# Order of the first loads and place of two waits in the attention block of a Trainium2 kernel

## The diff under test

In SyncE's program the twelve transfers of batch 0's second stack half move to the front of the block, ahead of `raw`, and `wo` moves behind the first stack half of batch 1. VectorE's conversion of the routing constants and its wait for their six loads move from ahead of the loop to the start of batch 1, and its wait for the count of 13 to the start of batch 2. TensorE's waits move likewise: that for `rows` and `near` to just ahead of batch 0, that for `wo` and the six loads to the start of batch 1, that for the count of 13 to the start of batch 2.

```diff
--- before.py
+++ after.py
@@ -640,13 +640,13 @@
                 sp.wait_ge(c["x1"].sem, c["x1"].value(n))
                 sp.dma_start(sc["x1"][n], x1[n % 2][:, :, :]).then_inc(c["x1_out"].sem, 16)
 
+            load_stacks(sp, sc, qs, ks, c["stack"], 0, 0, 1)
             for i, pair_ in enumerate(PE_PAIRS):
                 sp.dma_start(raw[i], sc["diag"][2 * pair_:2 * pair_ + 2, :, P - 1:P - 1 + NEAR_W].rearrange("h k j -> k h j")).then_inc(c["raw_in"], 16)
-            sp.dma_start(wo[:, :, :], a["wo"].rearrange("(c p) e -> p c e", p=P)).then_inc(c["once"], 16)
             values_in(0)
-            load_stacks(sp, sc, qs, ks, c["stack"], 0, 0, 1)
             maxima(0, 0)
             load_stacks(sp, sc, qs, ks, c["stack"], 1, 1, 0)
+            sp.dma_start(wo[:, :, :], a["wo"].rearrange("(c p) e -> p c e", p=P)).then_inc(c["once"], 16)
             for dst_, src in ((gate, a["gateT"].rearrange("(c p) e -> p c e", p=P)), (wsh, a["shared"]), (wsd, a["shared_dn"]),
                               (ebias, a["ebias"].to_broadcast([P, NE])),
                               (regions, a["regions"]), (before32, a["before"])):
@@ -922,12 +922,14 @@
                 if j == NH2 + 2:
                     split_max(0, 0)
                 row_max(0, j)
-            v.wait_ge(r["init"], 11)
-            v.wait_ge(r["once"], 6 * 16)
-            v.tensor_copy(before[:, :], before32[:, :]).then_inc(r["init"], 1)
-            v.tensor_scalar(carry[:, :], regions[:, :], 1.0, None, ALU.add).then_inc(r["init"], 1)
-            v.wait_ge(r["init"], 13)
             for n in range(B):
+                if n == 1:
+                    v.wait_ge(r["init"], 11)
+                    v.wait_ge(r["once"], 6 * 16)
+                    v.tensor_copy(before[:, :], before32[:, :]).then_inc(r["init"], 1)
+                    v.tensor_scalar(carry[:, :], regions[:, :], 1.0, None, ALU.add).then_inc(r["init"], 1)
+                if n == 2:
+                    v.wait_ge(r["init"], 13)
                 batch(n)
             tail()
 
@@ -1341,14 +1343,17 @@
 
             for j in range(NH2):
                 scores(0, j)
-            t.wait_ge(c["once"], 16)
-            t.wait_ge(c["rows"], 64)
-            t.wait_ge(c["near"], NEAR_DONE)
             maxima_back(0, 0, lambda: None)
             for j in range(NH2, NS - 4 * CATCH_UP):
                 scores(0, j)
-            t.wait_ge(r["init"], 13)
+            t.wait_ge(c["rows"], 64)
+            t.wait_ge(c["near"], NEAR_DONE)
             for n in range(B):
+                if n == 1:
+                    t.wait_ge(c["once"], 16)
+                    t.wait_ge(r["once"], 6 * 16)
+                if n == 2:
+                    t.wait_ge(r["init"], 13)
                 batch(n)
             tail()
```

## The computation

```python
q = (layernorm(x) @ Wq).reshape(B, S, H, D).transpose(0, 2, 1, 3)
kv = (ctx @ Wkv).reshape(B, K, 2, H, D)                      # k and v
scores = einsum('bhsd,bhkd->bhsk', q, k) + rel_bias[buckets].transpose(2, 0, 1)[None]
out = einsum('bhsk,bhkd->bshd', softmax(scores), v).reshape(B, S, E)
x = x + out @ Wo
# MoE on layernorm(x): sigmoid gate, 4 of 8 groups, 6 of 32 experts, weights normalised and scaled by 2.5
combine = zeros((T, E)).at[arange(T)[:, None], topk_idx].add(tw)
routed = sum over experts e of combine[:, e] * (silu(xf @ g_e.T) * (xf @ u_e.T)) @ down_e.T
x = x + routed + shared_expert(xf)
```

## Where the time went without the edit

| | |
|---|---|
| median of three runs | 1280.38 us (1279.89 to 1281.26) |
| the profiled execution's own time | 1281.8 us |
| its span | 1279.8 us |
| busy: PE, DVE, ACT, POOL | 1128.7, 803.5, 595.3, 655.8 us |
| mean granted TensorE clock | 0.948 of full speed |
| q1 (transfers issued by the engines) | 157.36 MB, 50.6% of 16 engines' span |

### Profiler output for the unedited kernel

The page is one execution under the profiler, slowest core; times in us unless marked ns, Lnnn a source line. Parts: engine busy times, 40 slices in busy tenths (PEclk is TensorE's granted clock), DMA queues, the critical chain, the costliest instruction groups (busy, mean ns, idle before and its releaser), DMA issues. The chain is left out here.

```text
span 1279.8 us, 23836 instructions
## 1 busy us (share of the span) xinstructions
PE 1128.7 (88%) x5707; PEld 663.0 (52%) x5708; DVE 803.5 (63%) x2054; ACT 595.3 (47%) x1471; POOL 655.8 (51%) x679
## 2 busy tenths in 40 slices
PE   4589565999999999999997999399999999999876
PEld 1355311344434343434343465288888788888632
DVE  4466265988898989898951444055555555555766
ACT  1345221667666666666676332144444444444300
POOL 0001020436268888888888776055555555555500
PEclk9889755999999999999999999699999999999989
DMA  6968986838284949484421775485555555555798
GB/s 150 174 217 272 255 106 96 99 56 116 45 119 117 164 115 162 122 154 120 107 106 63 316 315 191 139 308 174 171 162 169 171 168 165 167 169 169 259 359 341
DMA packets 121235, 219.07 MB, mean 171 GB/s; under 512 B 19577, under 2 KB 94928, under 8 KB 117988
## 3 DMA queue, kind: packets, MB, share of 16 engines
q1 hardware_dynamic: 96972, 157.36, 50.6%
q0 software_dynamic: 19968, 56.67, 12.3%
q10 hardware_dynamic: 4224, 4.19, 0.9%
HBM read 126.77 MB, written 95.56 MB: 174 GB/s over the span
## 5 line engine op out<-in xcount | busy, mean ns | idle before, releaser
L701 DVE TENSOR_REDUCE at_nm<-at_s 128x1 f32<-128x512 f32 x512 | 325.3, 680 | 82.9 <-PE at_s L1130 79.3
L941 ACT ACTIVATE at_pr<-at_st 128x512 f32<-128x512 f32 x512 | 283.4, 598 | 171.0 <-PE at_st L1144 147.8
L1465 POOL DMA_INDIRECT y<-ex_y,ex_wi x224 | 220.3, 983 | 193.3 <-issue 112.3
L1051 POOL TENSOR_TENSOR at_pr<-at_pr,weights 128x436 f32<-128x436 f32 (+1 forms) x192 | 214.4, 1121 | 143.9 <-ACT at_pr L941 141.6
L1557 PE MATMUL ex_up<-weights,ex_xT 128*128 x896 | 235.7, 386 | 5.6 <-issue 5.5
L1130 PE MATMUL at_s<-weights 96*128 96x512 bf16 x512 | 205.0, 406 | 37.6 <-PEq L242 15.0
L1071 POOL DMA_INDIRECT slots<-rt_rows,rt_slots x192 | 189.5, 987 | 57.6 <-issue 44.9
L1144 PE MATMUL at_st<-weights 111*128 111x512 bf16 x512 | 193.8, 386 | 14.3 <-DVE rt_carry L928 13.5
L1557 PEld LDWEIGHTS ex_up<-weights,ex_xT 128*128 128x128 f32 x896 | 168.2, 192 | 41.1 <-issue 19.9
L1486 ACT ACTIVATE ex_sg<-ex_up 128x128 f32<-128x128 f32 x224 | 62.1, 277 | 210.5 <-PE ex_up L1557 210.5
L1164 PE MATMUL at_o<-at_pr,at_vt 128*32 128x512 f32 x1024 | 136.7, 606 | 9.4 <-POOL at_pr L1051 9.4
(11 more groups left out here) (165 smaller groups left out, 1251.0 us busy)
## 6 DMA issues: line engine op xcount, KB each, us to landing
ex_x<-slots SPq DMA_DIRECT2D x224, 160.0 KB, 2.4
weights<-parts SPq DMA_DIRECT2D x192, 128.0 KB, 7.6
weights<-y SPq DMA_DIRECT2D x16, 1536.0 KB, 13.5
parts<-pr_parts SPq DMA_DIRECT2D x8, 1536.0 KB, 5.6
weights<-in_experts SPq DMA_DIRECT2D x8, 1536.0 KB, 22.1
slots<-rt_padrow SPq DMA_DIRECT2D x33, 160.0 KB, 1.8
pr_x<-in_x SPq DMA_DIRECT2D x8, 512.0 KB, 7.9
pr_cT<-in_ctxT SPq DMA_DIRECT2D x8, 512.0 KB, 8.1
```

Source lines behind the costliest of these rows:

```text
L701: v.reduce_max(nm[:, j:j + 1], sp_[j % 3][:, :], X, negate=True).then_inc(c["mx"].sem, 1)
L941: s.activation(pr[k % 4][:, j, :], st_[m % 3][:, :], ACT.Exp).then_inc(c["ex"].sem, 1)
L1051: g_.tensor_tensor(pr[k % 4][:, :, lo:hi], pr[k % 4][:, :, lo:hi], near[:, h_:h_ + 2, at:at + hi - lo], ALU.mult).then_inc(c["mul"].sem, 1)
L1465: g.indirect_dma_start(sc["y"], bass.IndirectOffsetOnAxis(ap=wi[u][:, 1:2].bitcast(U32), axis=0), y[u % YR][:, :], None, bounds_check=NY - ...
```

## Measured

Change in run time: -1.6%.

The changed kernel takes 1259.4 us (median of 4 runs, 1258.65 to 1260.95), the kernel before 1280.76 us on the same occasions (1279.89 to 1281.26). The ratio is 0.9836, with a 95% interval of 0.9818 to 0.9853: 21.4 us less.

The account below looks back on a forecast made before the run. Transfers were taken to set the pace ahead of batch 0, with 22.9 us of TensorE waits on the path; with tables ending near 193, batch 0 begins there instead of 212.1, 19 us less: 1261.4 us, range 1256.5 to 1268.

Parts of the forecast that it names:

- the wait for the routing constants: TensorE's idle time ahead of batch 0's first chunk, for the constants' conversion; claimed to go entirely, 13.5 us.
- the stack half would land near 180 us: Ahead of the second half of the score tiles: put first, transfers land near 180 us, leaving about 2 of 9.37 us.
- the two idle times are separate and add up: TensorE's waits ahead of batch 0, 9.37 us for the stack half and 13.52 us for the constants, together 22.9 us.
- the table chain: Ahead of batch 0: raw follows the stack, lands near 184 us, tables end near 193 after a 9.1 us chain.
- the tables and the score tiles would end within 1.5 us of each other: Just ahead of batch 0: tables end near 193 us, the second half's 16 score tiles near 191.5 us.
- transfers set the pace of the whole stretch: From the attention block's start at 158 us to batch 0's first chunk at 212.14 us, transfers set the pace.
- a shift ahead of the batches survives: Behind batch 0's start: a chain of compute-bound batches, so a shift (forecast 19 us) should survive to the end.
- The way to the other side: Later loads collide with batch 0; a stall eating all 19 us and 3 more gives 1283 us; slower given 0.02.

## Looking back

### Why the prediction was right

The main cause: TensorE's idle time ahead of batch 0 shrank, by 13.4 us where it had stood for the routing constants and by 7.4 us where it had stood for the second stack half (the twelve transfers with the second half of batch 0's q and k). Batch 0's first chunk begins at 191.09 us instead of 212.14 us, 21.05 us sooner, and the end of the span moves by 20.9 us, of a measured 21.4 us (1280.76 to 1259.4). The prediction was 1261.4 us with a range of 1256.5 to 1268.

- That the wait for the routing constants (13.52 us on TensorE) would go entirely: right; 0.16 us, for another reason, stands in its place. In the changed kernel no engine waits for the constants; they land near 205 us and are read at 253.54 us. With the moved waits alone, and the loads in the old order, batch 0 began at 196.46 us and the kernel took 1266.05 us, 12.7 us less than the kernel before on that chip (1278.71 us).
- That the stack half would land near 180 us, leaving 2 us of a 9.37 us wait: right. It came at 180.65 us and left 1.94 us. With the new order of the loads alone, and the conversion of the constants still ahead of batch 0, batch 0 began at 205.17 us and the kernel took 1272.95 us, 5.8 us less than the kernel before on that chip.
- That the two idle times are separate and add up: right in kind. Alone the parts move batch 0's start by 15.7 and 7.0 us, together by 21.05 us; the remainder of 1.7 us is inside the 2 us by which the stack's landing varied between two executions with the same order of loads.
- That the table chain (`raw`, the copies and the additions that make the position tables from it), moved behind the stack, would end last and take some of the gain back: right in kind, but its size was too large, and this is the term that missed. The prediction let raw land near 184 us, 4 us behind the stack, and batch 0 begin near 193. Raw landed at 181.88 us, 1.2 us behind the stack, since the slow rate did not last: the queue moved 114 GB/s from 160 to 178 us, with the stack in it, and 344 GB/s from 180 to 182 us. The chain then took 9.1 us as read from the kernel before (to 190.99 us). That is the 2 us between the forecast 1261.4 and the measured 1259.4.
- That the tables and the score tiles would end within 1.5 us of each other: right, they end within 0.2 us. The 16 score tiles were ready at 190.9 us, where the prediction had 191.5. A kernel with raw put back ahead of the stack began batch 0 3.75 us later (2.8 us counted from the start of the block), bound by the stack. One with the values ahead of raw began it 2.16 us later, bound by the tables. So this order of the queue stands close to where the two chains balance.
- That transfers set the pace of the whole stretch: only in part. Until 178 us VectorE did, with the maxima of the first half of the score tiles (19.2 us of work in both kernels), and no order of the loads could bring the second half forward past that. The forecast took account of it, by letting only 2 us of waiting stay.
- That a shift ahead of the batches survives: right. It is 21.07, 21.05 and 21.05 us at three landmarks between 208 and 309 us of the changed kernel, and 20.9 us at the end.
- The way to the other side, that the later loads collide with batch 0 and cost up to 22 us: did not come about. In the 208.5 us from just ahead of batch 0, TensorE's waits in both kernels agree to 0.1 us but for the one that went. Batch 1's first stack half, now issued from 185.5 us, left no wait on TensorE; its second half left 0.9 us, as before. The margin was small. The queue moved 114 GB/s from 192 to 200 us, 202 in the next microsecond and 366 in the one after, so this stack half had left it by about 201 us (an estimate from these rates). TensorE made batch 1's first score tile at 203.94 us, 12.9 us into batch 0, where the prediction had some 11.

Behind the table chain's place in the queue stands a rule of the Trainium skill: the page "DMA: Bandwidth & Descriptors", section "Queues, rings and completion order", says that on each DMA engine the descriptors are consumed in the order of the ring. This case agrees: whatever was issued behind the twelve stack transfers landed behind them, raw at 181.88 us though it was issued from 163.72, while with raw put back in front it landed at 172.61 us and the stack at 184.76. (The page speaks of the order in which descriptors are consumed; that the landings follow it is what these traces show.) The same page's "Rules for kernel authors" says to issue a transfer early and wait on its semaphore late; the moved waits are the second half of that rule, and the traces price it here at 13.5 us.

### What to carry to other kernels

Where several loads share one queue at the start of a stage, write down for each the time at which its first reader is ready and the length of the chain behind it, and order the queue by that; the time of the stage is then the later of the chains, and putting one load forward pays only until the next chain binds. A wait written ahead of a loop because its data are "constants" costs what the last of the loads takes, though the first reader may come much later: place it at the iteration that reads. Check that a later wait has really no earlier reader, and read the gain at the first instruction of the steady state, since a chain that is bound by computation carries it to the end. A shift of one or two microseconds can still be lost on the way: with raw put back in front, batch 0 began 3.75 us later and the traced execution ended 1.3 us later.

### What the runs showed of the hardware that was not expected

The same stack transfers, in the same place of the same queue, ended 2 us apart in two executions, on two chips: TensorE was set free at 188.34 us in the kernel before and at 186.38 us in the kernel with the moved waits alone, 30.1 and 28.4 us after the block's first load was issued. Whether the chip or the execution makes the difference is not shown.

TensorE's granted clock stayed at its lower level (1.2 GHz, shown as 0.50) through the stretch in which it made one score tile every 0.6 us. It rose to 2.4 GHz only after batch 0 had begun. Windows of the changed kernel (us, busy of PE, PEld, DVE, ACT and POOL, then granted clock, DMA share, GB/s):

```profile
160.00:178.00 18.00, 17.06 (x29) 2.91 (x28) 18.00 (x31) 0.00 (x0) 0.00 (x0) 0.50 1.12 114
...
193.00:195.00 2.00, 2.00 (x8) 0.90 (x7) 1.88 (x3) 0.28 (x2) 0.95 (x1) 0.50 1.15 118
195.00:197.00 2.00, 2.00 (x8) 1.00 (x7) 1.05 (x2) 1.07 (x2) 0.00 (x0) 0.56 1.13 116
197.00:199.00 2.00, 1.77 (x6) 0.30 (x4) 2.00 (x4) 1.13 (x2) 0.29 (x1) 1.00 1.16 118
```

From 160 to 178 us the busy column gives TensorE 17.06 of 18 us, at a clock of 0.50 throughout. At the low clock the same work looks busier: a score tile starting at 194.57 us takes TensorE 0.63 us, one starting at 197.39 us, behind the rise, 0.39 us. VectorE, busy for all 18 us, sets the pace. The moment of the rise follows from the mean of its window: 0.56 from 195 to 197 us, between the levels 0.50 and 1.00, puts it at 196.8 us, 5.7 us after batch 0's start. In the kernel before it also came 5.7 us after. With the moved waits alone, where TensorE went from the score tiles into batch 0 without a stop, it came 3.2 us after:

```profile
196.50:198.50 2.00, 2.00 (x6) 0.56 (x5) 1.98 (x5) 1.11 (x2) 0.00 (x0) 0.50 1.14 124
198.50:200.50 2.00, 2.00 (x11) 1.13 (x11) 2.00 (x4) 0.48 (x2) 0.96 (x1) 0.71 1.12 123
200.50:202.50 2.00, 1.89 (x10) 0.48 (x7) 1.97 (x4) 1.52 (x4) 0.00 (x0) 1.00 1.16 125
```

With raw put back in front of the stack, again without a stop, it came 3.4 us after batch 0's start (194.84 us):

```profile
194.80:196.80 2.00, 2.00 (x6) 0.51 (x4) 1.98 (x5) 1.04 (x2) 0.00 (x0) 0.50 1.15 115
196.80:198.80 2.00, 2.00 (x9) 1.08 (x9) 1.97 (x4) 0.41 (x2) 0.95 (x1) 0.65 1.14 115
```

The Trainium skill's page "TensorE: Matmul & The Clock Gate", section "What's actually happening", says that "the default state is throttled, and activity releases the throttle". The rows agree with it as far as they go: each rise came some microseconds into batch 0, where TensorE works more densely than before it. They do not say why it came 2.5 us sooner in two kernels. The missing stop is not shown to be the reason: after a stop of 0.16 us (the changed kernel) the rise came at 5.7 us, after one of 14.4 us (the new order of the loads alone) at 4.6 us. The early rise was worth about 1 us: batch 0's second round of maxima began 16.3 us after the batch's start in those two kernels, against 16.9 us with the new order alone and 17.3 us in the changed kernel and in the kernel before.
